# Norm sums kept in PSUM, four small VectorE operations folded away, and a new order of calls in a two-layer decoder

### What is the reference?

```python
x = ln(x + L0_attn(x))          # 16 heads, rotary, linear attention (no softmax)
x = ln(x + L0_xattn(x, ctx))    # 16 heads of 8, softmax over 128 context rows, then a two-layer MLP
x = ln(x + L0_ffn(x))           # mixture of 8 experts, top 2, each expert two linear maps
x = ln(x + L1_attn(x))          # selective scan: dt = softplus(z) * (0.1 - 0.001) + 0.001
x = ln(x + L1_xattn(x, ctx))    # softmax cross attention, one head
x = ln(x + L1_ffn(x))           # three hard decision trees of 16 leaves give q, k, v; softmax attention
```

### What does the change do?

- The residual sums of norms 1, 3, 4 and 5 are written back into the PSUM bank that they read from, and bn_stats and the normalizing operation read them there. Norms 0 and 2 keep their sum in SBUF (`ln_r`).
- `moe_index_float` is gone: the comparison with iota reads the unsigned indices (2 executions).
- `ssm_base` is gone: the factor 0.1 - 0.001 goes into the constant `arep`, and `ssm_dt` adds 0.001 / 0.099 (2 executions).
- The first half of the expert weights is loaded ahead of the mlp pack, and the second behind it.
- The lists of calls of TensorE, VectorE, ScalarE and GpSimd are in a new order. The number of `fill` calls goes from 26 to 32; all other calls of TensorE are the same ones.

```diff
-            for p in ("heads", "mlp"):
+            def load_pack(p):
                 sp.dma_start(packs[p][:], t[p]).then_inc(pack_in[p], 16)
-            for i in range(2):
+
+            def load_experts(i):
                 es = slice(i * E // 2, (i + 1) * E // 2)
                 sp.dma_start(experts[:, :, es, :], t["experts"][:, :, es, :]).then_inc(expert_in[i], 16)
-            sp.dma_start(packs["scan"][:], t["scan"]).then_inc(pack_in["scan"], 16)
+
+            load_pack("heads"); load_experts(0); load_pack("mlp"); load_experts(1); load_pack("scan")
...
-                                -1.0, None, ALU.mult)._wait_ge(arate_ready, 1).then_inc(scan_dve, 1)
+                                DT_MIN - DT_MAX, None, ALU.mult)._wait_ge(arate_ready, 1).then_inc(scan_dve, 1)
...
+            def summed(h, w):
+
+                return ln_r[h] if w in (0, 2) else P[h][{1: 1, 3: 0, 4: 0, 5: 2}[w]]
+
             def ln_stats(h, w):
                 for b in range(G):
-                    i = V.bn_stats(ln_st[h][:, b, :], cols(ln_r[h], b))
+                    i = V.bn_stats(ln_st[h][:, b, :], cols(summed(h, w), b))
...
-                    i = V.tensor_scalar(cols(dst, b), cols(ln_r[h], b), ln_mv[h][:, b, 0:1], ln_rs[h][:, b, :],
+                    i = V.tensor_scalar(cols(dst, b), cols(summed(h, w), b), ln_mv[h][:, b, 0:1], ln_rs[h][:, b, :],
...
-                step(h, V.tensor_tensor(ln_r[h][:], P[h][1][:, 0:T], x1[h][:], ALU.add)._wait_ge(xattn_ps[h], 1))
+                step(h, V.tensor_tensor(P[h][1][:, 0:T], P[h][1][:, 0:T], x1[h][:], ALU.add)._wait_ge(xattn_ps[h], 1))
...
-            def moe_index_float(h):
-                step(h, V.tensor_copy(topf[h][:, :, 0:2], topi[h][:, :, 0:2])._wait_ge(lg_read[h], 1))
...
-            def ssm_base(h):
-                step(h, V.tensor_scalar(dt[h], dt[h], DT_MAX - DT_MIN, DT_MIN, ALU.mult, ALU.add)._wait_ge(dve_step[h], steps[h]))
-
             def ssm_dt(h):
                 own(h)
-                V.scalar_tensor_tensor(dt[h], za[h], DT_MAX - DT_MIN, dt[h], ALU.mult, ALU.add)._wait_ge(sp_log[h], 1).then_inc(dt_ready[h], 1)
+                V.scalar_tensor_tensor(dt[h], dt[h], DT_MIN / (DT_MAX - DT_MIN), za[h], ALU.add, ALU.add)._wait_ge(sp_log[h], 1).then_inc(dt_ready[h], 1)
```

Of the lists, two places that the prediction speaks of. On VectorE, behind the first norm of half 0:

```diff
-            attn0_sum(0); prep_biases(); ln_stats(0, 0); ln_aggr(0); normalize(0, 0); attn0_sum(1); ln_stats(1, 0)
-            ln_aggr(1); normalize(1, 0); q_rows(0); score_max(0, 0); score_shift(0, 0); score_max(0, 1)
+            attn0_sum(0); prep_biases(); ln_stats(0, 0); ln_aggr(0); normalize(0, 0); ctx_values(1); q_rows(0)
+            attn0_sum(1); ln_stats(1, 0); score_max(0, 0); score_shift(0, 0); score_max(0, 1); ln_aggr(1)
```

On TensorE, from the end of half 0's scan to its trees:

```diff
-            moe_experts(1, 0); moe_experts(1, 1); ssm_gather(0, 1); fill(0, 0, 0); fill(0, 0, 0); ssm_turn(0)
-            moe_experts(1, 2); moe_experts(1, 3); fill(0, 1, 0); fill(0, 1, 0); fill(0, 1, 0); fill(0, 1, 0)
-            fill(0, 1, 0); fill(0, 1, 0); fill(0, 1, 0); fill(0, 1, 0); turn(0, 4); fill(0, 0, 0); fill(0, 0, 0)
-            att_scores(0, 0); fill(0, 0, 0); fill(0, 0, 0); fill(0, 0, 0); turn(1, 3); att_turn(0, 0); ssm_in(1)
-            att_out(0, 0); ssm_rates(1, 0); ssm_inp(1); ssm_rates(1, 1); ssm_rates(1, 2); turn(0, 5)
+            moe_experts(1, 1); moe_experts(1, 2); fill(0, 0, 0); fill(0, 0, 0); ssm_gather(0, 1); moe_experts(1, 3)
+            ssm_turn(0); fill(0, 1, 0); fill(0, 1, 0); fill(0, 1, 0); fill(0, 1, 0); fill(0, 1, 0); fill(0, 1, 0)
+            fill(0, 1, 0); fill(0, 1, 0); fill(0, 1, 0); fill(0, 1, 0); fill(0, 1, 0); turn(0, 4); fill(0, 0, 0)
+            fill(0, 0, 0); att_scores(0, 0); fill(0, 0, 0); fill(0, 0, 0); fill(0, 0, 0); fill(0, 0, 0)
+            att_turn(0, 0); fill(0, 0, 0); turn(1, 3); att_out(0, 0); ssm_in(1); fill(0, 1, 0); fill(0, 1, 0)
+            ssm_rates(1, 0); ssm_inp(1); turn(0, 5); ssm_rates(1, 1); ssm_rates(1, 2); tree_nodes(0)
```

More of the change, by code:

```diff
@@ L155, in decoder @@
         h1T = halves("h1T", [128, 2, T])
-        top, topf = halves("top", [128, G, 8]), halves("topf", [128, G, 8])
+        top = halves("top", [128, G, 8])
         topi = halves("topi", [128, G, 8], U32)
@@ L569, in _ @@
[L569 to L573, removed]
@@ L614, in _ @@
-            tree_leaves(0, 23); tree_leaves(1, 19); tree_leaves(1, 20); tree_hidden(1, 22); tree_hidden(1, 23)
-            tree_mask(1, 22); tree_mask(1, 23); att_turn(1, 1); tree_leaves(1, 21); tree_leaves(1, 22)
-            tree_leaves(1, 23); att_out(0, 1); att_out(1, 1)
+            ctx_ak(0); attn0_out(0); attn0_kv(1); ctx_av(0); attn0_mix(1); ctx_hk(1); ctx_hv(1); ctx_ak(1)
+            ctx_mk(0); turn(0, 1); attn0_out(1); ctx_av(1); heads_q(0); fold_expert(0, 0); ctx_mk(1); scores(0, 0)
@@ new lines, in _ @@
+            scores(0, 1); fold_expert(0, 1); scores_turn(0, 0); scores(0, 2); scores(0, 3); scores_turn(0, 1)
+            fold_expert(0, 2); scores_turn(0, 2); scores(0, 4); scores_turn(0, 3); turn(1, 1); fold_expert(0, 3)
+            scores(0, 5); heads_q(1); scores_turn(0, 4); values(0, 0); scores(0, 6); scores(0, 7)
+            scores_turn(0, 5); scores(1, 0); scores_turn(0, 6); fold_expert(1, 0); scores_turn(0, 7); scores(1, 1)
+            values(0, 1); scores(1, 2); fold_expert(1, 1); mlp_in(0); scores_turn(1, 0); fold_expert(1, 2)
@@ new lines, in _ @@
+            mlp_out(0); scores_turn(1, 1); scores(1, 3); scores(1, 4); fold_expert(1, 3); fold_scan(); scores(1, 5)
+            turn(0, 2); fold_step(); scores_turn(1, 2); moe_logits(0); moe_experts(0, 0); moe_experts(0, 1)
+            scores(1, 6); scores_turn(1, 3); moe_experts(0, 2); moe_experts(0, 3); values(1, 0); scores_turn(1, 4)
+            scores(1, 7); scores_turn(1, 5); turn(0, 3); scores_turn(1, 6); fill(0, 1, 0); fill(0, 1, 0)
+            scores_turn(1, 7); ssm_in(0); values(1, 1); ssm_inp(0); ssm_rates(0, 0); ssm_rates(0, 1); mlp_in(1)
@@ new lines, in _ @@
+            ssm_rates(0, 2); ssm_rates(0, 3); ssm_rates(0, 4); mlp_out(1); ssm_rates(0, 5); ssm_rates(0, 6)
+            ssm_rates(0, 7); ssm_gather(0, 0); turn(1, 2); fill(0, 0, 0); moe_logits(1); moe_experts(1, 0)
+            moe_experts(1, 1); moe_experts(1, 2); fill(0, 0, 0); fill(0, 0, 0); ssm_gather(0, 1); moe_experts(1, 3)
+            ssm_turn(0); fill(0, 1, 0); fill(0, 1, 0); fill(0, 1, 0); fill(0, 1, 0); fill(0, 1, 0); fill(0, 1, 0)
+            fill(0, 1, 0); fill(0, 1, 0); fill(0, 1, 0); fill(0, 1, 0); fill(0, 1, 0); turn(0, 4); fill(0, 0, 0)
@@ new lines, in _ @@
+            fill(0, 0, 0); att_scores(0, 0); fill(0, 0, 0); fill(0, 0, 0); fill(0, 0, 0); fill(0, 0, 0)
+            att_turn(0, 0); fill(0, 0, 0); turn(1, 3); att_out(0, 0); ssm_in(1); fill(0, 1, 0); fill(0, 1, 0)
+            ssm_rates(1, 0); ssm_inp(1); turn(0, 5); ssm_rates(1, 1); ssm_rates(1, 2); tree_nodes(0)
+            ssm_rates(1, 3); ssm_rates(1, 4); tree_hidden(0, 0); tree_hidden(0, 1); tree_mask(0, 0); tree_sel(0)
+            ssm_rates(1, 5); tree_mask(0, 1); tree_hidden(0, 2); tree_mask(0, 2); ssm_gather(1, 0); ssm_rates(1, 6)
@@ new lines, in _ @@
+            ssm_rates(1, 7); tree_hidden(0, 3); tree_leaves(0, 0); tree_leaves(0, 1); tree_mask(0, 3)
+            tree_leaves(0, 2); tree_hidden(0, 4); tree_mask(0, 4); tree_hidden(0, 5); tree_mask(0, 5)
+            ssm_gather(1, 1); tree_hidden(0, 6); tree_leaves(0, 3); ssm_turn(1); tree_hidden(0, 7); tree_mask(0, 6)
+            tree_leaves(0, 4); tree_mask(0, 7); tree_leaves(0, 5); tree_leaves(0, 6); tree_hidden(0, 8); turn(1, 4)
+            tree_mask(0, 8); tree_hidden(0, 9); tree_mask(0, 9); att_scores(1, 0); tree_hidden(0, 10)
@@ new lines, in _ @@
+            tree_leaves(0, 7); tree_leaves(0, 8); att_turn(1, 0); tree_mask(0, 10); tree_hidden(0, 11)
+            tree_mask(0, 11); att_out(1, 0); tree_hidden(0, 12); tree_mask(0, 12); tree_leaves(0, 9)
+            tree_leaves(0, 10); tree_leaves(0, 11); tree_hidden(0, 14); tree_hidden(0, 13); turn(1, 5)
+            tree_leaves(0, 12); tree_mask(0, 13); tree_mask(0, 14); tree_nodes(1); tree_hidden(1, 1)
+            tree_hidden(1, 0); tree_mask(1, 0); tree_mask(1, 1); tree_sel(1); tree_hidden(0, 15); tree_mask(0, 15)
@@ new lines, in _ @@
+            tree_hidden(1, 3); tree_hidden(1, 2); tree_mask(1, 2); tree_leaves(1, 0); tree_leaves(1, 1)
+            tree_hidden(1, 4); tree_mask(1, 3); tree_hidden(0, 16); tree_mask(1, 4); tree_leaves(1, 2)
+            tree_hidden(1, 5); tree_mask(0, 16); tree_hidden(0, 17); tree_mask(1, 5); tree_mask(0, 17)
+            tree_hidden(1, 6); tree_mask(1, 6); tree_leaves(1, 3); tree_hidden(1, 7); tree_hidden(1, 8)
+            tree_mask(1, 7); tree_mask(1, 8); tree_leaves(0, 13); tree_leaves(1, 4); tree_leaves(0, 14)
@@ new lines, in _ @@
+            tree_leaves(1, 5); tree_hidden(1, 10); tree_hidden(1, 9); tree_mask(1, 9); tree_hidden(0, 18)
+            tree_mask(0, 18); tree_leaves(1, 6); tree_leaves(1, 7); tree_leaves(0, 15); tree_mask(1, 10)
```

(76 more changed lines are left out.)

83 lines of the change are left out of this document (2 added, 81 removed).

### What did one profiled run look like?

One profiled execution on the slowest core, in us unless ns is written; L12 is line 12 of the kernel. 1 busy time (PEld: TensorE's weight loads), 2 busy tenths in 40 slices (PEclk: granted clock), 3 DMA queues, 4 the chain that ended last, 5 costly groups with the idle time before them and its releaser, 6 DMA issues.

```text
span 169.6 us, 3036 instructions; the slowest of 8 cores (167.3 to 169.6 us)
## 1 busy us (share of the span) xinstructions
PE 154.6 (91%) x1104; PEld 117.7 (69%) x1104; DVE 107.7 (64%) x279; ACT 65.6 (39%) x167; POOL 32.1 (19%) x42
## 2 busy tenths in 40 slices
PE   0798979999999998999799999999999999999970
PEld 0647966765795665887546788686878878888960
DVE  0069667788678998389999589696354231223263
ACT  3002632444325284755311574632343522314212
POOL 7200751000004000038620105860100000000000
PEclk9999999999999999999999999999999999999997
DMA  3999999970000000000000000000000000000002
GB/s 71 224 305 338 334 321 350 351 282 2 0 4 0 0 0 4 0 4 2 0 0 0 0 4 0 0 0 0 4 2 0 0 4 2 0 0 0 4 0 62
DMA packets 3054, 11.33 MB, mean 67 GB/s; under 512 B 256, under 2 KB 1792, under 8 KB 2400
## 3 DMA queue, kind: packets, MB, share of 16 engines
q1 hardware_dynamic: 3040, 11.14, 20.6%
HBM read 10.88 MB, written 0.26 MB: 66 GB/s over the span
## 4 chain that ended last, share of the span: by engine, by line
PE 65%; DVE 23%; issue 4%; ACT 2%; DMA 2%; DVEq 0%; SPq 0%
PE bank L531 12%; PE bank L549 8%; PE bank L341 7%; PE bank L447 5%; DVE ln_r L805 5%; DVE experts L839 5%; PE bank L557 4%; PE bank L367 3%; PE bank L354 3%; PE bank L395 3%; PE bank L538 3%; DMA pack_attn_in<-in_attn_in 2%; DVE ln_st L659 2%; DVE x L678 2%; PE bank L274 1%
## 5 line engine op out<-in xcount | busy, mean ns | idle before, releaser
L531 PE MATMUL bank<-xT,trees 128*128 128x256 f32 x96 | 27.2, 380 | 0.0
L878 DVE TENSOR_SCALAR experts<-bank,pack_scan 128x256 f32<-128x256 f32 x24 | 11.2, 478 | 22.6 <-PE bank L538 20.9
L1152 POOL TENSOR_TENSOR experts<-experts,pt 128x512 f32<-128x512 f32 x14 | 17.6, 1271 | 33.2 <-DVE experts L839 33.0
L1068 ACT ACTIVATE experts<-bank,pack_scan 128x256 f32<-128x256 f32 x24 | 11.2, 473 | 24.6 <-PE bank L538 24.6
L839 DVE TENSOR_TENSOR_SCAN experts<-experts,bank 128x512 f32<-128x512 f32 x16 | 18.7, 1204 | 1.5 <-PE bank L468 0.9
L531 PEld LDWEIGHTS bank<-xT,trees 128*128 128x128 f32 x96 | 16.3, 191 | 3.0
L549 PE MATMUL bank<-experts,trees 128*128 128x256 f32 x64 | 17.6, 381 | 0.0
L341 PE MATMUL bank<-kblk,qrow 128*128 128x512 f32 x32 | 16.2, 600 | 0.9 <-DVE qrow L733 0.9
L447 PE MATMUL bank<-pt,adecs 128*128 128x256 f32 x64 | 15.8, 384 | 0.2 <-DVE pt L822 0.2
L981 ACT ACTIVATE pt<-bank 128x512 f32<-128x512 f32 x16 | 9.5, 595 | 13.3 <-PE bank L354 11.1
L739 DVE TENSOR_REDUCE mx<-bank 128x4 f32<-128x512 f32 x16 | 11.0, 688 | 3.9 <-PE bank L341 3.8
(11 more groups left out here) (178 smaller groups left out, 263.9 us busy)
## 6 DMA issues: line engine op xcount, KB each, us to landing
experts<-in_experts SPq DMA_DIRECT2D x2, 2048.0 KB, 18.3
trees<-in_trees SPq DMA_DIRECT2D x1, 3072.0 KB, 30.4
pack_bits<-in_bits SPq DMA_DIRECT2D x1, 864.0 KB, 22.7
pack_heads<-in_heads SPq DMA_DIRECT2D x1, 643.5 KB, 7.4
pack_mlp<-in_mlp SPq DMA_DIRECT2D x1, 521.0 KB, 8.4
pack_scan<-in_scan SPq DMA_DIRECT2D x1, 333.5 KB, 21.0
xin<-in_x SPq DMA_DIRECT2D x2, 128.0 KB, 3.6
out<-xo SPq DMA_DIRECT2D x2, 128.0 KB, 1.8
```

The source lines that it names most:

```text
L531: m = MM(P[h][k % 2][:, 0:T], fw1[:, f, c, :], xT[h][:], start=True, stop=False)
L878: V.tensor_scalar(hid[h][k % 4], P[h][k % 2][:, 0:T], fb1[:, k:k + 1], 0.0, ALU.add, ALU.max)._wait_ge(hid_ps[h], k + 1).then_inc(hid_dve[ ...
L1068: A(hid[h][k % 4], P[h][k % 2][:, 0:T], ACT.Relu, bias=fb1[:, k:k + 1])._wait_ge(hid_ps[h], k + 1).then_inc(hid_act[h], 1)
L1152: Q.tensor_tensor(by_seq(hs[h][u % STATES], T), by_seq(hs[h][u % STATES], T), bc[h][:, T:2 * T].unsqueeze(1).to_broadcast([128, 2, T]), AL ...
```

### How fast was the old version?

| what | value |
|---|---|
| time, median of 3 | 171.29 us (171.06 to 171.39) |
| the profiled execution: its own time | 171.27 us |
| the profiled execution: span of the slowest core | 169.6 us |
| spans of the eight cores | 167.3 to 169.6 us |
| PE busy, share of the span | 154.6 us, 91% |
| DVE busy | 107.7 us, 64% |
| ACT busy | 65.6 us, 39% |
| POOL busy | 32.1 us, 19% |
| DVE busy in 75 to 90 us | 14.76 of 15 us |
| PE busy in 100 to 160 us | 60.00 of 60 us |
| DVE busy in 120 to 160 us | 12.56 of 40 us |
| PE busy in 160 to 170 us | 4.13 of 10 us |
| granted TensorE clock, mean of the cores | 0.990 to 0.995 |
| chain that ended last | PE 65%, DVE 23%, issue 4%, ACT 2%, DMA 2% |

### What did the forecast say?

The prediction took TensorE to bound the kernel to about 54 us, VectorE to about 97, TensorE in the trees from about 100 to 163. Gains of 0.45, 0.34 and 0.3 us sum to 1.1: 171.3 to 170.2 us, range 168.5 to 171.9.

### Faster or slower?

The kernel now needs 0.71% more time.

The changed kernel takes 172.47 us (median of 4 runs, 172.24 to 172.79), the kernel before 171.34 us (4 runs, 171.06 to 171.40). The ratio is 1.0071, with a 95% interval of 1.005 to 1.0092: it is slower by 0.7%, or 1.1 us. The profiled executions took 172.24 us after and 171.27 us before.

The account below looks back on a forecast made before the run.

Parts of the forecast that it names:

- The trees start earlier: Trees, 100 to 163 us: half 0's attention ahead of half 1's scan starts them earlier; bound by TensorE, so zero.
- Half 0's rows of q come before half 1's norm: First score matmul, which waited 0.90 us for these rows: 0.9 us less, half perhaps given back, so 0.45 us gained.
- Four small operations dropped: VectorE stretch to about 97 us: two index conversions count in full, 0.34 us, two operations on dt half, 0.3 us.
- Sums in PSUM count as nothing: Norm sums kept in PSUM: same bytes read by the same number of operations, so zero.
- The other side: Six fills, 2.6 us of TensorE, half hitting ready work, and late half 1 stalling trees: 172.1 us; slower had chance 0.23.

### Why was the prediction wrong?

The main cause of the outcome is the new order of the calls behind the start of half 1's scan. With that stretch alone put back in the old order, the changed kernel took 171.38 us, the time of before (ratio 1.0000, 0.9979 to 1.0021), against 172.47 us with the new order. TensorE's waits from there to the end were 1.46 us before, 3.02 us after and 1.80 us with the stretch put back, at the same products. So the order has 1.2 us of the loss. The sums in PSUM are a smaller second cause, some 0.4 us.

**The trees start earlier, and since TensorE's products stay the same that is worth nothing, but costs nothing.** This is the step that failed, with a term put at zero. I read PE busy in 60.00 of 60 us and took the products for all there is. I also called VectorE two thirds idle from 100 us on; that holds from 120 us (12.56 of 40 us busy), but from 100 to 120 us, where half 1's scan runs, it was busy in 16.47 of 20. Before, TensorE's full busyness rested on the order: half 0's trees filled the gaps in half 1's chain. The new order puts three tree blocks fewer there. Half 1 passes its fifth norm 1.8 us sooner, but no product of the end waits for that, while TensorE waits 1.56 us longer: 0.36 us more at the nodes of half 0, 0.34 us at a ReLU that VectorE makes behind the scan, 0.25 and 0.20 us at half 1's last two transposes, and smaller ones; 0.15 and 0.14 us of the waits at the transposes went when the sums were put back in SBUF. The busy figure itself hardly shows it, 59.83 of 60 us, since the ends of matmuls are modelled and cover short waits.

**Half 0's rows of q come before half 1's norm, 0.45 us.** The mechanism was right, and the size a little too large. The first score product came 1.86 us earlier, 0.4 us of it by where the trace starts, and TensorE no longer waited ahead of it. From half 0's first norm to its second the time fell from 33.20 to 32.87 us on every core, so 0.33 us was kept, by all that changed in that stretch together.

**Four small operations dropped, 0.64 us.** In the old order the price was near. With all lists of calls in their old order, the stretch from half 0's second norm to the first rate product of half 1's scan took 45.76 us against 46.44 before, 0.68 us less. The sums in PSUM are in this figure too, since they took VectorE's normalizing pair of half 1's second norm from 1.53 to 0.70 us there, and no run splits the two. The time of that kernel was 171.53 us (ratio 1.0010, 0.9985 to 1.0036), and there the weights of the MLP came later than the old order expects, behind which TensorE waited 2.15 us at 22 us on the slowest core. In the changed kernel the stretch took 46.36 us, so the new order gave 0.6 us back, for which the prediction has no term; it wasn't the fills (46.35 us with six of them out), and which calls did it stays open. Up to the start of half 1's scan TensorE's fills and waits together fell by 0.40 us, where the prediction had 1.1.

**Sums in PSUM count as nothing.** Wrong in size: the operations are as many, but they take longer. The normalizing operation takes 404 ns from PSUM and 343 ns from SBUF. With the sums back in SBUF the kernel took 172.01 us, 0.46 us less by the medians; its trace has 0.41 us less of TensorE's waits behind the start of half 1's scan and 0.16 us less at the end. The intervals of the two kernels overlap, so the size is less sure than the direction in the trace.

**The other side: six fills and a half 1 that is pushed back make the trees wait, 172.1 us.** That its time came near the measured 172.47 us was luck. Of its mechanism only TensorE's waits in the trees were there, and not from the reason given. Half 1's first norm was pushed back, from 21.24 to 28.60 us, but its second came 0.8 us earlier than before and its fifth 1.8 us, and TensorE waited in the trees all the same. The fills did nothing: with six of them taken out the kernel took 172.77 us, ratio 1.0091 (1.0061 to 1.0121) to the kernel before, not less than with them, and the wait for VectorE behind them grew from 0.21 to 0.88 us where three were taken out. A fill had also been priced by the first five of the kernel, 0.43 us each; the eleven at 88 us took 2.62 us, 0.24 us each. The sum behind 172.1 us isn't given: half of the fills' 2.6 us on top of 170.2 makes 171.5, and the other 0.6 us has no working.

### What carries over to other kernels?

Here one engine was busy throughout a stretch, an earlier start of a chain that feeds it was worth nothing, and independent work between that chain's steps was what kept it busy. So count how much independent work stands between each step and the product that needs it, ahead of and behind the change. Sum the bottleneck engine's time into products, fillers and waits from start to start of its instructions, since a busy share with modelled ends hid waits of 0.1 to 0.4 us here. Time a gain between two steps of the kernel and not from the start of the trace, which moved by 0.4 us. Treat an order as one piece: a call moved ahead on one engine is priced by where the call that it needs stands on the other, and two orders joined at a seam can be slower than both (174.54 us here, against 171.53 and 172.47).

### What did the runs show of the hardware?

**A wait of TensorE cost three of eight cores a second time, by the clock.** TensorE's clock on the slowest core of the kernel in which four calls of TensorE and a ReLU of VectorE were moved ahead within the new order (175.70 us), which made TensorE wait some 2.2 us for the scan at 113 us (stretch, length, busy times of TensorE, its weight loads, VectorE, ScalarE and GpSimd, granted clock, DMA share and GB/s):

```profile
104.00:112.00 8.00, 7.74 (x52) 5.79 (x51) 4.88 (x7) 3.76 (x8) 5.70 (x5) 1.00 0.00 0
112.00:116.00 4.00, 1.83 (x16) 1.10 (x18) 3.33 (x4) 0.47 (x1) 1.26 (x1) 0.98 0.00 0
116.00:124.00 8.00, 7.64 (x43) 5.45 (x36) 3.63 (x11) 1.72 (x5) 0.73 (x1) 0.80 0.01 2
124.00:132.00 8.00, 7.74 (x43) 6.08 (x42) 3.34 (x12) 3.19 (x11) 0.00 (x0) 1.00 0.00 1
```

After that wait the granted clock was 0.80 over the next 8 us, a part of them at 1.2 GHz, the lower of its two levels. It was so on three of the eight cores: cores 0, 5 and 6 had a mean clock of 0.979 to 0.980 and spans of 173.4 to 174.1 us, the other five 0.990 to 0.992 and 171.0 to 172.2 us. All eight waited 2.16 to 2.17 us; what set the three apart isn't shown. Behind the start of half 1's scan the three lost 1.6 us more than the other five. The kernel with the old order up to half 1's scan and the new one behind it (174.54 us) shows it after a wait of 2.16 us at 22 us: four instructions of the score product took 3.44 us there, and 1.98 us in the kernel before. It was so on two cores, which waited 2.16 and 2.19 us; the clock of the other six, which waited 1.8 us or less, stayed at 1.00 there. In the kernels before and after, whose waits in mid-kernel are about 1 us at most, the clock was 1.00 in these stretches.

**Reading the sum from PSUM keeps VectorE out of GpSimd's way.** Half 1's second norm is made while GpSimd works on the scan of half 0. VectorE's pair in the kernel before, then the timeline of VectorE and of GpSimd in the changed kernel with its sums back in SBUF:

```profile
80.64 1.53 DVE L678 TENSOR_SCALAR x<-ln_r,ln_mv,ln_rs 128x128 f32<-128x128 f32 x2
...
80.62 1.42 DVE L685 TENSOR_SCALAR x<-ln_r,ln_mv,ln_rs 128x128 f32<-128x128 f32 x2 [0.28 <-ACT ln_rs L943]
...
80.42 1.27 POOL L1152 TENSOR_TENSOR experts<-experts,pt 128x512 f32<-128x512 f32 x1 [0.39 <-DVE experts L840]
```

and in the changed kernel:

```profile
79.94 0.73 DVE L685 TENSOR_SCALAR x<-bank,ln_mv,ln_rs 128x128 f32<-128x128 f32 x2 [0.25 <-ACT ln_rs L943]
...
79.77 1.29 POOL L1152 TENSOR_TENSOR experts<-experts,pt 128x512 f32<-128x512 f32 x1 [0.42 <-DVE experts L840]
```

The pair takes 1.42 us from SBUF beside a GpSimd operation (the first of the two 1.16 us, the second 0.34), and 0.73 us from PSUM beside the same one. The 1.31 us that half 1's first norm took in the kernel before are the first case too, since a GpSimd operation ran beside it and ended 0.35 us ahead of the pair's end. The Trainium skill has a rule for this on its page "SBUF — State Buffer", section "Who interferes with whom": a `tensor_scalar` in a 2-port mode and a GpSimd operation exclude each other for a whole instruction, and a VectorE instruction with at most one SBUF input outside these modes doesn't contend. The trace agrees: the pair from SBUF ends 0.35 us behind the end of the GpSimd operation, the pair from PSUM ends ahead of it. So sums in PSUM have a price and a gain here, 61 ns each time and 0.7 us once, and the place of the norm decides which counts: TensorE's waits ahead of half 1's scan were 0.19 us shorter with the sums in PSUM, those behind it 0.41 us longer.
